# A mixture-of-experts stage rewritten: all expert weights held in SBUF, 512 tokens at a time, the next layer norm inside the stage

### What is the reference?

```python
logits = xn @ router_w + router_b
top_w, top_i = top_k(softmax(logits), 2);  top_w /= sum(top_w)
mask = zeros(T, 8).at[t, top_i].set(top_w)
h1 = gelu(einsum('td,nde->tne', xn, W1) + b1)            # every expert, every token
y  = sum_n mask[:, n] * (einsum('tne,nef->tnf', h1, W2) + b2)
x1 = x + silu(y) * s0
xn1 = (x1 - mean(x1)) / sqrt(var(x1) + 1e-5)
```

### What was edited?

The stage becomes one function without barriers inside. All of W1 and W2 (16 loads of 1 MB, in a layout prepared on the host) go to SBUF once. There are 8 windows of 512 tokens, their `xn` transposed into two buffers. An expert step is four hidden tiles (32 matmuls, then Gelu with the bias b1 in the activation), and eight output tiles (32 matmuls), which VectorE adds to `acc`; TensorE does the first half of a step ahead of the second half of the step before. The bias b2 is one matmul for all experts with the transposed routing weights, copied by ScalarE into `acc` ahead of the window's first sum. Routing works on the whole window at once, during the experts of the window before. In the last expert of a window VectorE also does silu by tanh, product, sum (this on GpSimd) and the next norm for each 128 tokens. The norm stage is gone.

```diff
-    w["l0_w1"] = np.ascontiguousarray(ins["L0_ffn_W1"])
+    m1 = np.asarray(ins["L0_ffn_W1"], np.float32).astype(BF16NP)
+    w["l0_w1"] = np.ascontiguousarray(m1.reshape(8, 8, 128, 512).transpose(0, 2, 1, 3).reshape(8, 128, 4096))
+    m2 = np.asarray(ins["L0_ffn_W2"], np.float32).astype(BF16NP)
+    w["l0_w2"] = np.ascontiguousarray(m2.reshape(8, 4, 128, 1024).transpose(0, 2, 1, 3).reshape(8, 128, 4096))
...
-def emit_moe_combine(b: Bld, xn_bf, x_src, s_src, x1_dst):
...
+def emit_moe(b: Bld, xn_bf, x_src, s_src, x1_dst, xn1_dst, xn1f_dst):
...
+    w1 = [sb(f"w1_{e}", 8 * 512, BF16) for e in range(8)]
+    w2 = [sb(f"w2_{e}", 4 * 1024, BF16) for e in range(8)]
+    xT = [sb(f"xT{i}", 8 * 512, BF16) for i in range(2)]
+    hb = [sb(f"h{i}", 4 * 512, BF16) for i in range(2)]
+    acc = [sb(f"acc{j}", 1024) for j in range(4)]
+    xt = [sb(f"xt{i}", 1024) for i in range(3)]
+    st = [sb(f"st{i}", 1024) for i in range(3)]
+    ob = [sb(f"ob{i}", 1024, BF16) for i in range(2)]
...
+    Ab = [b.psum2(f"m0_A{i}", [128, 512], F32, ctx) for i in range(2)]
+    Yb = [b.psum2(f"m0_Y{i}", [128, 512], F32, ctx) for i in range(4)]
+    Zb = b.psum2("m0_Z", [128, 512], F32, ctx)
+    Tb = b.psum2("m0_T", [128, 512], F32, ctx)
...
+    @b.blk.sync
+    def _(eng):
+        def xload(w, kc):
+            eng.dma_start(xT[w % 2][:, 512 * kc:512 * (kc + 1)],
+                          xn_bf[512 * w:512 * (w + 1), 128 * kc:128 * (kc + 1)], transpose=True).then_inc(l_x[w % 2].sem, 16)
+
+        def sload(q):
+            if q >= 3:
+                eng.wait_ge(st_x[q % 3].sem, st_x[q % 3].at(16 * (q // 3)))
+                eng.wait_ge(st_f[q % 3].sem, st_f[q % 3].at(16 * (q // 3)))
+            eng.dma_start(xt[q % 3][:], x_src[128 * q:128 * (q + 1), :]).then_inc(l_s[q % 3].sem, 16)
+            eng.dma_start(st[q % 3][:], s_src[128 * q:128 * (q + 1), :]).then_inc(l_s[q % 3].sem, 16)
+
+        def save(q):
+            r = slice(128 * q, 128 * (q + 1))
+            eng.wait_ge(po_x.sem, po_x.at(q + 1))
+            eng.dma_start(x1_dst[r, :], xt[q % 3][:]).then_inc(st_x[q % 3].sem, 16)
+            eng.wait_ge(dv_n.sem, dv_n.at(q + 1))
+            eng.dma_start(xn1_dst[r, :], ob[q % 2][:]).then_inc(st_n[q % 2].sem, 16)
+            eng.wait_ge(dv_nf.sem, dv_nf.at(q + 1))
+            eng.dma_start(xn1f_dst[r, :], st[q % 3][:]).then_inc(st_f[q % 3].sem, 16)
+        for kc in range(8):
+            xload(0, kc)
+        eng.dma_start(b2[:], W["l0_b2"]).then_inc(l_c.sem, 16)
+        eng.dma_start(rw[:], W["l0_rw"]).then_inc(l_c.sem, 16)
+        eng.dma_start(b1[:], W["l0_b1"]).then_inc(l_c.sem, 16)
+        eng.dma_start(rb[:], W["l0_rb"].partition_broadcast(128)).then_inc(l_c.sem, 16)
+        eng.dma_start(rev[:], W["c0_rev"].partition_broadcast(128)).then_inc(l_c.sem, 16)
+        for kc in range(8):
+            xload(1, kc)
+        for q in range(3):
+            sload(q)
+        for w in range(NW):
+            if 1 <= w < NW - 1:
+                eng.wait_ge(pe_a.sem, pe_a.at(32 * w))
+                eng.wait_ge(pe_r.sem, pe_r.at(w))
+                for kc in range(8):
+                    xload(w + 1, kc)
+            for j in range(4):
+                q = 4 * w + j
+                save(q)
+                if q + 3 < NT:
...
+    @b.blk.tensor
+    def _(eng):
...
+        def first(i):
+            w, e = divmod(i, 8)
+            if w == 0:
+                eng.wait_ge(l_w[e].sem, l_w[e].at(32))
+            if e == 0:
+                eng.wait_ge(l_x[w % 2].sem, l_x[w % 2].at(128 * (w // 2 + 1)))
+            for m in range(4):
+                k = 4 * i + m
+                if k >= 2:
+                    eng.wait_ge(ac_h.sem, ac_h.at(k - 1))
+                for kc in range(8):
+                    inst = nc.tensor.matmul(Ab[k % 2][:], w1[e][:, 512 * kc + 128 * m:512 * kc + 128 * (m + 1)],
+                                            xT[w % 2][:, 512 * kc:512 * (kc + 1)], start=(kc == 0), stop=(kc == 7))
+                inst.then_inc(pe_a.sem, 1)
+
+        def second(i):
+            w, e = divmod(i, 8)
+            eng.wait_ge(ac_h.sem, ac_h.at(4 * i + 4))
+            if e == 0:
+                eng.wait_ge(dv_wT.sem, dv_wT.at(2 * w + 2))
+            for j in range(4):
+                for h in range(2):
+                    k = 8 * i + 2 * j + h
+                    if e == 0:
+                        z = 8 * w + 2 * j + h
+                        if z >= 1:
+                            eng.wait_ge(ac_z.sem, ac_z.at(z))
+                        nc.tensor.matmul(Zb[:], wT[0:40, 128 * j:128 * (j + 1)], b2[0:40, 512 * h:512 * (h + 1)],
+                                         start=True, stop=True).then_inc(pe_z.sem, 1)
+                    if k >= 4:
+                        eng.wait_ge(dv_y.sem, dv_y.at(k - 3))
+                    for kc in range(4):
+                        inst = nc.tensor.matmul(Yb[k % 4][:], hb[i % 2][:, 512 * kc + 128 * j:512 * kc + 128 * (j + 1)],
+                                                w2[e][:, 1024 * kc + 512 * h:1024 * kc + 512 * (h + 1)],
+                                                start=(kc == 0), stop=(kc == 3))
+                    inst.then_inc(pe_y.sem, 1)
+
+        eng.wait_ge(dv_0.sem, dv_0.at(1))
+        route(0)
+        for i in range(NI + 1):
+            if i < NI:
+                first(i)
+            if i == 0:
+                turn(0)
+            if i >= 1:
+                second(i - 1)
+                w, e = divmod(i - 1, 8)
+                if e == 4 and w + 1 < NW:
+                    route(w + 1)
+                if e == 6 and w + 1 < NW:
+                    turn(w + 1)
+
+    @b.blk.scalar
+    def _(eng):
+        for e in range(8):
+            eng.dma_start(w1[e][:], W["l0_w1"][e]).then_inc(l_w[e].sem, 16)
+            eng.dma_start(w2[e][:], W["l0_w2"][e]).then_inc(l_w[e].sem, 16)
+        eng.wait_ge(l_c.sem, l_c.at(80))
+
+        def gate(w):
+            eng.wait_ge(dv_d.sem, dv_d.at(w + 1))
+            eng.activation(gth[:], gd[:], AF.Tanh, scale=0.5).then_inc(ac_t.sem, 1)
+
+        for i in range(NI + 1):
+            if i < NI:
+                w, e = divmod(i, 8)
+                for m in range(4):
+                    k = 4 * i + m
+                    eng.wait_ge(pe_a.sem, pe_a.at(k + 1))
+                    if i >= 2 and m == 0:
+                        eng.wait_ge(pe_y.sem, pe_y.at(8 * (i - 2) + 8))
+                    eng.activation(hb[i % 2][:, 512 * m:512 * (m + 1)], Ab[k % 2][:], AF.Gelu,
+                                   bias=b1[:, 4 * e + m:4 * e + m + 1]).then_inc(ac_h.sem, 1)
+            if i == 0:
+                gate(0)
+            if i >= 1:
+                w, e = divmod(i - 1, 8)
+                if e == 0:
+                    for z in range(8 * w, 8 * w + 8):
+                        j, h = divmod(z % 8, 2)
+                        eng.wait_ge(pe_z.sem, pe_z.at(z + 1))
+                        if w > 0:
+                            eng.wait_ge(dv_a.sem, dv_a.at(z - 8 + 1))
+                            eng.wait_ge(ac_g.sem, ac_g.at(z - 8 + 1))
+                        eng.copy(acc[j][:, 512 * h:512 * (h + 1)], Zb[:]).then_inc(ac_z.sem, 1)
+                if e == 5 and w + 1 < NW:
+                    gate(w + 1)
+                if e == 7:
+                    for q in range(8 * w, 8 * w + 8):
+                        j, h = divmod(q % 8, 2)
+                        eng.wait_ge(dv_y.sem, dv_y.at(8 * (i - 1) + 2 * j + h + 1))
+                        if q >= 2:
+                            eng.wait_ge(dv_s.sem, dv_s.at(q - 1))
+                        eng.activation(th[q % 2][:], acc[j][:, 512 * h:512 * (h + 1)], AF.Tanh, scale=0.5).then_inc(ac_g.sem, 1)
+
+    @b.blk.vector
+    def _(eng):
...
+        def mix(q):
+            j = q % 4
+            w = q // 4
+            eng.wait_ge(l_s[q % 3].sem, l_s[q % 3].at(32 * (q // 3 + 1)))
+            eng.wait_ge(dv_y.sem, dv_y.at(8 * (8 * w + 7) + 2 * j + 2))
+            for h in range(2):
+                hs = slice(512 * h, 512 * (h + 1))
+                eng.scalar_tensor_tensor(st[q % 3][:, hs], acc[j][:, hs], 0.5, st[q % 3][:, hs], ALU.mult, ALU.mult).then_inc(dv_a.sem, 1)
+            for h in range(2):
+                hs = slice(512 * h, 512 * (h + 1))
+                eng.wait_ge(dv_a.sem, dv_a.at(2 * q + h + 1))
+                eng.wait_ge(ac_g.sem, ac_g.at(2 * q + h + 1))
+                eng.scalar_tensor_tensor(st[q % 3][:, hs], th[h][:], 1.0, st[q % 3][:, hs], ALU.add, ALU.mult).then_inc(dv_s.sem, 1)
+
+        def norm(q):
+            xx = xt[q % 3]
+            eng.wait_ge(po_x.sem, po_x.at(q + 1))
+            eng.bn_stats(bns[:, 0:6], xx[:, 0:512])
+            b.fence(eng, "v", eng.bn_stats(bns[:, 6:12], xx[:, 512:1024]))
+            b.fence(eng, "v", eng.bn_aggr(mv[:], bns[:]))
+            eng.tensor_scalar(ve[:], mv[:, 1:2], EPS_LN, None, ALU.add).then_inc(dv_v.sem, 1)
+            eng.wait_ge(po_r.sem, po_r.at(q + 1))
```

(230 more changed lines are left out.)

226 lines of the change are left out of this document (1 added, 225 removed).

### Where does the old version spend its time?

How to read it: one execution, slowest core, us unless ns; L and a number is a source line. 1 busy time by engine, 2 the same in 40 slices (tenths; PEclk the granted TensorE clock), 3 DMA queues, 4 the chain that set the end, 5 groups by cost and what they waited for, 6 DMA issues and landing times.

```text
span 14496.0 us, 146295 instructions; the slowest of 8 cores (14379.5 to 14496.0 us)
## 1 busy us (share of the span) xinstructions
PE 7369.4 (51%) x45800; PEld 3454.4 (24%) x45800; DVE 5708.7 (39%) x11321; ACT 2799.5 (19%) x5585; POOL 1943.0 (13%) x2377
## 2 busy tenths in 40 slices
PE   1113122131156876213434343468864578987799
PEld 0111111111112222000101011146651243433344
DVE  5443443434432333623232332335550253335343
ACT  0111101111101111012221212134440161116111
POOL 0110110101100000000000000024540131114111
PEclk9555555555567988656666566689987899999899
DMA  3102012121123334430000000035433233233422
GB/s 103 26 21 50 21 28 40 21 47 21 21 47 76 70 53 82 139 63 11 28 9 30 9 19 19 14 78 96 92 68 74 72 103 105 63 78 84 135 90 83
DMA packets 936218, 827.89 MB, mean 57 GB/s; under 512 B 640212, under 2 KB 766708, under 8 KB 930868
## 3 DMA queue, kind: packets, MB, share of 16 engines
q1 hardware_dynamic: 821300, 539.23, 15.6%
q0 software_dynamic: 110720, 244.70, 6.9%
q10 hardware_dynamic: 3456, 34.60, 0.7%
HBM read 483.41 MB, written 268.97 MB: 52 GB/s over the span
## 4 chain that ended last, share of the span: by engine, by line
PE 43%; DVE 25%; issue 10%; DMA 8%; ACT 7%; SPq 4%; DVEq 1%; POOL 0%; another core or an unknown queue 0%; ACTq 0%; POOLq 0%; PEldq 0%
PE fm_A L2424 4%; PE fm_G L2430 4%; PE a_psQ L1689 4%; DVE a_rrow L923 3%; PE fm_Y L2446 3%; PE a_psW L1694 3%; DVE a_phs L822 2%; PE moe_psC L546 2%; PE moe_psD L546 2%; PE moe_psB L529 2%; DMA a_phqf<-a_phq 2%; PE moe_psA L529 2%; DMA a_phq<-a_phs 2%; PE c_P L1287 1%; PE a_psQ L1815 1%
## 5 line engine op out<-in xcount | busy, mean ns | idle before, releaser
L836 POOL TENSOR_TENSOR a_phkt<-a_qk 128x256 bf16<-128x256 bf16 x512 | 376.2, 767 | 3193.0 <-ACTq L185 2985.0
L875 PE MATMUL a_psM<-a_qf,a_kf 16*128 16x128 bf16 x512 | 142.6, 279 | 1149.7 <-DMA a_phqf<-a_phq 1149.7
L2424 PE MATMUL fm_A<-fm_hT,fm_w 128*128 128x512 bf16 x2816 | 668.5, 380 | 26.6 <-DVE fm_mid L2508 24.8
L2430 PE MATMUL fm_G<-fm_hT,fm_w 128*128 128x512 bf16 x2816 | 666.4, 379 | 0.0
L2446 PE MATMUL fm_Y<-fm_w,fm_mid 128*128 128x512 bf16 x2816 | 617.3, 379 | 0.0
L897 PE MATMUL a_psBC<-a_rrowbf,a_ones 1*64 1x128 bf16 x512 | 143.2, 280 | 922.6 <-DVE a_rrowbf L924 922.6
L2508 DVE SCALAR_TENSOR_TENSOR fm_mid<-fm_A,fm_b,fm_gl 128x512 bf16<-128x512 f32 x352 | 263.3, 749 | 737.3 <-ACT fm_gl L2463 735.6
L822 DVE TENSOR_TENSOR a_phs<-a_qk 128x256 bf16<-128x256 bf16 x512 | 390.0, 829 | 404.9 <-ACTq L185 404.6
L885 PE MATMUL a_psO<-a_mt,a_v 128*65 128x128 bf16 x512 | 147.0, 287 | 791.1 <-DVE a_mt L919 791.1
L923 DVE RECIPROCAL a_rrow<-a_rrow 1x128 f32<-1x128 f32 x512 | 481.6, 941 | 55.1 <-DVE a_rrow L921 3.2
L2463 ACT ACTIVATE fm_gl<-fm_G,fm_b 128x512 bf16<-128x512 f32 x352 | 242.0, 688 | 1236.4 <-PE fm_G L2430 1236.4
(11 more groups left out here) (367 smaller groups left out, 16819.4 us busy)
## 6 DMA issues: line engine op xcount, KB each, us to landing
moe_w<-l_w POOLq DMA_DIRECT2D x64, 1024.0 KB, 14.3
ln_x<-x SPq DMA_DIRECT2D x64, 512.0 KB, 3.2
a_phq<-a_phs SPq DMA_DIRECT2D x64, 512.0 KB, 3.5
f_xattp<-fa_xr SPq DMA_DIRECT2D x64, 512.0 KB, 3.8
fm_hx<-f_xattp SPq DMA_DIRECT2D x128, 256.0 KB, 4.2
fm_ur<-f_xattp SPq DMA_DIRECT2D x64, 512.0 KB, 5.7
fm_w<-f_w ACTq DMA_DIRECT2D x22, 1024.0 KB, 23.6
s<-a_s POOLq DMA_DIRECT2D x32, 512.0 KB, 2.9
```

The source lines that it names most:

```text
L836: inst = eng.tensor_tensor(phk_tok[:, 256 * i:256 * (i + 1)].rearrange("p (i j) -> p i j", i=16), in0, in1, ALU.mult)
L2424: inst = nc.tensor.matmul(Ab[k % 2][:], w1[:, 2048 * pc + 128 * kc:2048 * pc + 128 * (kc + 1)], hT[:, 512 * kc:512 * (kc + 1)], start=(kc ...
L2430: inst = nc.tensor.matmul(Gb[k % 2][:], w1[:, 2048 * pc + 1024 + 128 * kc:2048 * pc + 1024 + 128 * (kc + 1)], hT[:, 512 * kc:512 * (kc + 1 ...
```

### What were the times without the change?

| what | us |
|---|---|
| time, median of 3 | 14403.97 (14398.82 to 14726.83) |
| the profiled execution's own time | 14497.51 |
| its span, slowest core | 14496.0 |
| PE busy | 7369.4 (51%) |
| DVE busy | 5708.7 (39%) |
| ACT busy | 2799.5 (19%) |
| POOL busy | 1943.0 (13%) |

### What happened to the run time?

Faster: a run takes 5.6% less time than it did.

| what | before, us | after, us |
|---|---|---|
| median of four runs each | 14565.4 | 13823.12 |
| lowest of these | 14398.82 | 13674.7 |
| profiled execution, slowest core's span | 14496.0 | 13673.2 |
| PE busy | 7369.4 | 7133.6 |
| DVE busy | 5708.7 | 5541.1 |

Two further executions of the kernel after took 13566.52 and 13541.37 us. The ratio is 0.944, with a 95% interval of 0.932 to 0.956: faster. On core 2 the rewritten stretch, from the first transpose to the start of the last normalising pass, fell from 2010 us (4041 to 6051 us) to 1150 us (4035 to 5185 us).

What follows compares the result with a forecast made beforehand. TensorE was taken as the limit inside the experts: 880 of matmuls plus 40, 60, 15, 175 and 45 gave about 1215 us in place of 2069, 850 saved, so 13,550 us, range 13,420 to 13,760.

Steps and rivals of the forecast that it cites:

- 4096 matmuls at 215 ns make 880 us: Experts after the change: 4096 large matmuls remain, at 215 ns each as in the last network stage, 880 us.
- 60 us of start: Start of the rewritten stretch: first transposes and weights, like the old gap between parts, estimated at 60 us.
- 40 us for routing, turning and the bias product: Rewritten stretch: routing, turning and the one bias product add an estimated 40 us to the large matmuls.
- 15 us for pacing by the 16 MB of weights: Rewritten stretch: the 16 MB of weights pace the work, adding an estimated 15 us.
- TensorE stalls 25 us at each of seven window ends, 175 in all: Window ends: ScalarE, in VectorE's chain, can't deliver the next Gelu; TensorE stalls about 25 us at each of seven, 175.
- 33 us for four rows: Last expert of a window: VectorE's passes and norms take some 9 us per 128 tokens, 33 us for four rows.
- The price of a norm pass: VectorE's work in a window's last expert: two norms per 128 tokens at 1.24 us each.
- the last tail is 45: End of the rewritten stretch: the last tail takes 45 us.
- The starting point: Old stretch from 4132 to 6201 us: 2069 us, from which the saving was counted.
- The strongest way to no gain: Window-end stalls keep TensorE at the low clock: matmuls 1760 us, kernel 14,430 us; chance within 2% 0.03, slower 0.01.
- a fifth of the matmuls: Old experts: one-row bias products are a fifth of the 1288 matmuls per part.

### Why was the prediction right?

The forecast was 850 us saved, a kernel of 13,550 us. Measured is a ratio of 0.944 (0.932 to 0.956), which on 14,404 us is 13,597 us; on core 2 the rewritten stretch fell from 2010 to 1150 us, by 860. The main cause is the one forecast: 567 of the 860 us are time in which TensorE stood idle between the parts, for routing and during the separate norm, and most of the other 293 is the one-row bias products (240 us when they alone were left out).

**Where the 860 us come from.** In the old stretch TensorE waited 341 us for transposed tokens (of the 346 some 5 lie ahead of the first transpose), 103 for routing, 30 between the two products of each expert, and 299 passed after its last matmul (last silu and stores, then the norm): 773 us. In the new one it waits 59 us at the start, 109 at the window ends and 10 elsewhere, and 28 pass after its last matmul: 206 us. That is 567 us; the other 293 are matmul time, 1237 us before and 944 after. With the 768 one-row bias products left out of the old kernel and nothing else changed, its stretch fell by 240 us. Its output groups (four matmuls each) then came every 1.015 us and the new kernel's come every 0.86, which for 512 groups makes 77 us more, an estimate; slower matmuls behind each wait and the new bias product take some of it back.

Runs show what the parts are worth in the new kernel. With 768 one-row products put back its stretch grew by 290 us; with the windows one after another, without any overlap, by 282; with the norm as a stage of its own again, by 167. These three are not a split of the 860: the run without overlap has seven ends with a wait of 52 us, where the old kernel had three of 98 to 102. The old routing and the old silu step were not put back by a run; their share is argued from the waits above and not shown.

**The step "4096 matmuls at 215 ns make 880 us"** held: groups of eight came every 1.73 us, 216 ns each, at a granted clock of 1.00 (2.4 GHz) between the window ends, which makes 883 us.

**The step "60 us of start"** held (59 us), and the first weights were in it, as forecast: the first window's eight transposes took 51.6 us to issue beside 16 MB of weights, the next eight 10.8. So loading all weights at the start may cost up to some 40 us there, an estimate that no run tests.

**The step "40 us for routing, turning and the bias product"** can't be read off alone: matmul time beyond 883 us is 944 - 883 = 61 us, of which 15 are the slower matmuls behind the waits; 46 are left.

**The step "15 us for pacing by the 16 MB of weights"** was wrong: after the start no matmul waited for weights. And with all weights loaded four times instead of once, 67 MB for 17, each load some 100 us ahead of its use, the stretch stayed at 1150 to 1162 us: in the new schedule, holding the weights in SBUF is not what makes the kernel fast.

**The step "TensorE stalls 25 us at each of seven window ends, 175 in all"** had the right chain (VectorE's rows, ScalarE's tanh ahead of the next Gelu, two PSUM banks for the first product) and was too large: each wait was 15.5 us, 109 in all, and the 16 matmuls behind it took 5.0 to 6.5 us in place of 3.6, which adds 15. The forecast put 33 us for four rows into the chain. Up to ScalarE's last tanh it took 25 us, since only two of the four rows' norms stand ahead of that tanh, and TensorE still had 10.4 us of work of its own. With the norm out of the chain the wait fell to 6.4 us, so each of these two norms costs some 4.5 us. The price of a norm pass was read from another stage's rows (1.24 us) and was 0.81; over two norms of two passes that is only 1.7 us of each wait. (The forecast's own sum has a slip as well: four rows of 9 us make 36, not 33.)

**The step "the last tail is 45"** was too large: 28 us passed between the end of the last matmul (5157.6 us) and the start of the last norm pass (5185.3 us).

**The starting point** was also too large: the 2069 us were read on the slowest core; six of the eight cores took 2010 to 2020. The sum came to 1215 us for 1150. So sum and starting point were some 60 us too large each, and that the difference came out within 10 us is luck. With only one of the two errors the forecast would have been 13,485 or 13,609 us, both inside its range.

**The strongest way to no gain,** matmuls kept at the lower clock by the waits at window ends, did not come: the two stretches with a window end that are shown had a granted clock of 0.76 and 0.72, a mean over both levels, and the 105 us behind each had 1.00.

**What the forecast passed over** is the price of the one-row products. It called them a fifth of the matmuls; they are 768 of 4864 without routing, about a sixth, but each cost about two matmul slots, 0.42 us for 0.2155, where it ended a group of eight. The forecast did not need the price, since it counted what remains and not what goes.

### What carries over to other kernels?

Look for one-row matmuls that end an accumulation group: a bias in the activation, or one product for many groups, takes away two slots for each, and where neither can be had, rows of zeros up to full height halve the price. A transfer saved is worth nothing by itself when no wait ends on it: here four times the weight traffic, loaded well ahead, cost nothing. What residency buys must be read from the waits, and from what the loads run beside: 16 MB at once at the start went with transposes that took 51.6 us in place of 10.8. Fuse a small stage into a busy one where its engine has spare time, and then see which engine has that work ahead of what feeds TensorE: here the norm, done by VectorE ahead of ScalarE's tanh, cost 64 us of TensorE's time and saved a stage of 245.

### What did the runs show of the hardware that was not expected?

A one-row matmul of 512 columns among full-height ones cost 0.42 us of TensorE's time (2.15 - 1.73), a full-height one in the same place 0.21 (1.94 - 1.73), though its own row shows 0.385 against 0.379 us. Over 768 products in the stage that was 290 us against 154. The trace shows the difference at the weight loads: the one-row products have 329.5 us of idle time before them in all, some 0.42 before each weight load, the full-height ones 2.2. The Trainium skill, "TensorEngine Tiling (Array Packing)", Key Properties, says that changing the tiling mode drains TensorE. This case would agree in direction, with 0.21 us for each one-row product with its change in and back; that a one-row matmul is such a change of mode is argued, and no run here shows it.

After a wait of 15.4 us TensorE's first 16 matmuls took 6.41 us, at a granted clock of 0.53 (4244.3 to 4250.3 us), near the lower of its two levels (1.2 GHz); 16 at the upper level took 3.62 with their last end. Behind the other six waits of the stage they took 5.0 to 6.5 us.
